# Graph attention on one core: last masks on GpSimd, residual from the transposed x, value copy on ScalarE, first mix's pieces reordered

### What is the reference?

```python
# T = N = 512 targets and neighbours, D = 128, 8 heads of 16
msg = h_neigh[None] + E[adj]                    # adj is 0 or 1
q = (x @ Wq.T + bq).reshape(T, 8, 16)
k = (msg @ Wk.T + bk).reshape(T, N, 8, 16)
v = (msg @ Wv.T + bv).reshape(T, N, 8, 16)
scores = einsum('bhd,bnhd->bhn', q, k) / 4
attn = softmax(where(adj == 0, -1e9, scores)); attn = where(adj == 0, 0, attn)
y = einsum('bhn,bnhd->bhd', attn, v).reshape(T, D) @ Wo.T + bo
out = layernorm(x + y)                          # per row, eps 1e-5
```

### Which lines change?

GpSimd masks shifted tiles 29 and 31 too; the two bias matmuls of these tiles and the two bias tiles that VectorE made for them go. The residual x + bo is made transposed, by GpSimd ahead of its first mask, from the x transposed that is loaded anyway, in place of one from rows of x after the last mask. The values are copied from PSUM by ScalarE without their bias bv; bv comes in through the turn of the mixed tile, which is now a float32 matmul with a matrix holding the identity and bv, and no longer a transpose. The guard against a sum of zero moves from VectorE's maximum into the copy of the mixed tile. The bias matmul of a head's first tile goes ahead of its score matmul. The first mix's pieces follow tiles 17, 21, 25, 27 in the order 0, 2, 1, 3. At the end ScalarE takes both roots ahead of its two normed tiles and issues the first store itself.

```diff
-POOL_TILES = tuple(range(1, 28, 2))
+POOL_TILES = tuple(range(1, 32, 2))
-MIX_AFTER = (19, 23, 25, 27)
+MIX_AFTER = (17, 21, 25, 27)
+MIX_CHUNKS = (0, 2, 1, 3)
...
-            sp.dma_start(bv_all[:], bv.to_broadcast([PARTS, D])).then_inc(bv_loaded, 16)
...
-            sp.dma_start(x_rows[:], x.rearrange("(t p) d -> p t d", p=PARTS)).then_inc(resid_loaded, 16)
-            sp.dma_start(bo_all[:], bo.to_broadcast([PARTS, D])).then_inc(resid_loaded, 16)
+            sp.dma_start(turn_in[:], turn_pack).then_inc(turn_loaded, 16)
...
                 stack(pool, pair, 5, stacked_by_pool[pair])
+            nc.gpsimd.tensor_scalar(resid_t[:], x_t, bo_col, None, ALU.add).then_inc(resid_ready, 1)
...
-            nc.gpsimd.tensor_tensor(resid[:], x_rows[:],
-                                    bo_all[:].unsqueeze(1).to_broadcast([PARTS, TILES, D]),
-                                    ALU.add).then_inc(resid_ready, 1)
...
+                masked_here = s not in POOL_TILES and s not in DVE_TILES
+                if masked_here and c == 0:
+                    nc.tensor.matmul(ps, identity_b[:], bias_cols[:, c, :], start=True, stop=False)
+                if c == 0:
+                    pe.wait_ge(max_rows_ready, h + 1)
...
-                    last = nc.tensor.transpose(ps[:, n * PARTS:(n + 1) * PARTS],
-                                               mixed[:, g, t * PARTS:(t + 1) * PARTS], identity)
+                    last = nc.tensor.matmul(ps[:, n * PARTS:(n + 1) * PARTS],
+                                            mixed[:, g, t * PARTS:(t + 1) * PARTS],
+                                            turn_in[:, g * PARTS:(g + 1) * PARTS], start=True, stop=True)
...
-                nc.tensor.matmul(y_ps[t], identity, resid[:, t, :], start=True, stop=False)
+                nc.tensor.matmul(y_ps[t], resid_t[:, t * PARTS:(t + 1) * PARTS], identity, start=True, stop=False)
...
-                for c, after in enumerate(MIX_AFTER):
+                for c, after in zip(MIX_CHUNKS, MIX_AFTER):
...
                     max_rows(h + 1)
+                    if h + 1 == VALUES_COPY_HEAD:      # 1
+                        act.wait_ge(v_projected, CHUNKS)
+                        nc.scalar.copy(values[:, :, :, 0:D_HEAD],
+                                       mix_ps[:].rearrange("p (c h d) -> p c h d", c=CHUNKS, h=N_HEADS)
+                                       ).then_inc(values_ready, 1)
...
-                nc.scalar.copy(mixed[:, 1, cols], mixed_ps[1][half]).then_inc(mixed_copied, 1)
+                nc.scalar.activation(mixed[:, 1, cols], mixed_ps[1][half], ACT.Identity,
+                                     bias=tiny_col).then_inc(mixed_copied, 1)
...
             take_root(0)
+            take_root(1)
             act.wait_ge(minus_mean_ready, 1)
             for t in range(2):
-                if t == 1:
-                    take_root(1)
...
+            act.wait_ge(normed_by_act, 2)
+            act.dma_start(out[0:T // 2, :].rearrange("(t p) d -> p t d", p=PARTS),
+                          normed[:, 0:2, :]).then_inc(stored, 16)
...
-                nc.vector.tensor_scalar(total[:, t, heads], ps[:, :, :, D_HEAD], TINY, None,
-                                        ALU.max).then_inc(total_ready, 1)
-                dve.wait_ge(total_ready, n + 1)
-                nc.vector.reciprocal(per_total[:, t, heads], total[:, t, heads]).then_inc(per_total_ready, 1)
+                nc.vector.reciprocal(per_total[:, t, heads], ps[:, :, :, D_HEAD]).then_inc(per_total_ready, 1)
...
-                if i == VALUES_AFTER:
-                    dve.wait_ge(v_projected, CHUNKS)
-                    dve.wait_ge(bv_loaded, 16)
-                    nc.vector.tensor_tensor(values[:, :, :, 0:D_HEAD],
...
-                if i == N_HEADS * TILES - 1:
-                    late_bias_of(1)
-                    late_bias_of(3)
...
             stats_of(1)
+            moments_of(1)
             per_deviation(0)
...
-            moments_of(1)
             per_deviation(1)
```

More of the change, by code:

```diff
@@ L56 @@
 SCORE_SCALE = float(D_HEAD) ** -0.5
-TINY = 1e-30
+TINY = 1e-20
 LARGEST = 3e38
@@ L61 @@
 EPS = 1e-5
-POOL_TILES = tuple(range(1, 28, 2))
+POOL_TILES = tuple(range(1, 32, 2))
 DVE_TILES = (20, 22, 24, 26)
 LEAD = 8
-MIX_AFTER = (19, 23, 25, 27)
+MIX_AFTER = (17, 21, 25, 27)
+MIX_CHUNKS = (0, 2, 1, 3)
 COPY_AFTER = 28
 TURN_FIRST_AT = 4
-VALUES_AFTER = 12
+VALUES_COPY_HEAD = 1
 BIAS_AFTER = 4
@@ L88, in graph_attention @@
     eye: bass.AP,
-    x: bass.AP,
     adj: bass.AP,
     adj_t: bass.AP,
-    bv: bass.AP,
-    bo: bass.AP,
+    turn_pack: bass.AP,
     out: bass.AP,
@@ L112, in sem @@
             return ctx.enter_context(nc.semaphore(name))
-        q_in = sb("q_in", [PARTS, T + D + 1 + FIRST_HEADS], fp32)
+        q_in = sb("q_in", [PARTS, T + D + 2 + FIRST_HEADS], fp32)
         k_in = sb("k_in", [PARTS, N + 2 * D + 3], fp32)
@@ L119, in graph_attention @@
         of_head = [q_in[:, T + D + 1 + h:T + D + 2 + h] for h in range(FIRST_HEADS)]
+        bo_col = q_in[:, T + D + 1 + FIRST_HEADS:T + D + 2 + FIRST_HEADS]
         h_t, wk_t, wv_t = k_in[:, 0:N], k_in[:, N:N + D], k_in[:, N + D:N + 2 * D]
@@ L123, in graph_attention @@
         identity = eye_in[:]
-        x_rows = sb("x_rows", [PARTS, TILES, D], fp32)
         adj_rows = sb("adj_rows", [PARTS, TILES, N], i32)
         adj_cols = sb("adj_cols", [PARTS, CHUNKS, T], i32)
-        bv_all = sb("bv_all", [PARTS, D], fp32)
-        bo_all = sb("bo_all", [PARTS, D], fp32)
+        turn_in = sb("turn_in", [PARTS, N_GROUPS * PARTS + 1], fp32)
+        tiny_col = turn_in[:, N_GROUPS * PARTS:N_GROUPS * PARTS + 1]
         identity_b = sb("identity_b", [PARTS, PARTS], bf16)
@@ L151, in graph_attention @@
         mixed = sb("mixed", [PARTS, N_GROUPS, T], fp32)
-        total = sb("total", [PARTS, TILES, N_HEADS], fp32)
         per_total = sb("per_total", [PARTS, TILES, N_HEADS], fp32)
@@ L155, in graph_attention @@
         attended_t = sb("attended_t", [PARTS, T], fp32)
-        resid = sb("resid", [PARTS, TILES, D], fp32)
+        resid_t = sb("resid_t", [PARTS, T], fp32)
         stats = sb("stats", [PARTS, TILES, 6], fp32)
@@ L179, in graph_attention @@
         eye_loaded = sem("eye_loaded")
-        bv_loaded = sem("bv_loaded")
-        resid_loaded = sem("resid_loaded")
+        turn_loaded = sem("turn_loaded")
         msg_ready = sem("msg_ready")
@@ L216, in graph_attention @@
         mixed_turned = sem("mixed_turned")
-        total_ready = sem("total_ready")
         per_total_ready = sem("per_total_ready")
@@ L271, in _ @@
             sp.dma_start(o_in[:], o_pack).then_inc(o_loaded, 16)
-            sp.dma_start(x_rows[:], x.rearrange("(t p) d -> p t d", p=PARTS)).then_inc(resid_loaded, 16)
-            sp.dma_start(bo_all[:], bo.to_broadcast([PARTS, D])).then_inc(resid_loaded, 16)
[L274 to L277, removed]
+            sp.dma_start(turn_in[:], turn_pack).then_inc(turn_loaded, 16)
+            sp.wait_ge(normed_ready, 2)
+            sp.dma_start(out[T // 2:T, :].rearrange("(t p) d -> p t d", p=PARTS),
+                         normed[:, 2:4, :]).then_inc(stored, 16)
             sp.wait_ge(stored, 32)
@@ L311, in _ @@
                 nc.gpsimd.tensor_tensor(words, words, adj_cols[:, c, :], ALU.mult).then_inc(edges_kept_by_pool, 1)
-            pool.wait_ge(edges_kept_by_pool, len(POOL_TILES))
-            pool.wait_ge(resid_loaded, 32)
-            nc.gpsimd.tensor_tensor(resid[:], x_rows[:],
-                                    bo_all[:].unsqueeze(1).to_broadcast([PARTS, TILES, D]),
-                                    ALU.add).then_inc(resid_ready, 1)
         @block.tensor
@@ L369, in col_tile @@
                 h, c = divmod(s, CHUNKS)
-                if c == 0:
-                    pe.wait_ge(max_rows_ready, h + 1)
                 if s == 0:
@@ L380, in col_tile @@
                     pe.wait_ge(bias_cols_ready, 1)
-                if s == POOL_TILES[-1] + 1:
-                    pe.wait_ge(bias_cols_ready, 3)
                 if s >= COL_BANKS:
@@ L385, in col_tile @@
                 ps = col_ps[:, s % COL_BANKS, :]
-                masked_later = s in POOL_TILES or s in DVE_TILES
+                masked_here = s not in POOL_TILES and s not in DVE_TILES
[3 more added lines that the diff above has]
+                    pe.wait_ge(max_rows_ready, h + 1)
                 last = nc.tensor.matmul(ps, keys[0:SHIFTED_ROWS, h, c * PARTS:(c + 1) * PARTS],
-                                        queries[0:SHIFTED_ROWS, h, :], start=True, stop=masked_later)
-                if not masked_later:
+                                        queries[0:SHIFTED_ROWS, h, :], start=not (masked_here and c == 0),
+                                        stop=not (masked_here and c > 0))
+                if masked_here and c > 0:
                     last = nc.tensor.matmul(ps, identity_b[:], bias_cols[:, c, :], start=False, stop=True)
@@ L417, in turn_mixed @@
             def turn_mixed(ps, g, tiles):
```

(28 more changed lines are left out.)

### Where does the old version spend its time?

One profiled execution on the slowest core, in us unless ns is written; L12 is line 12 of the kernel. 1 busy time (PEld: TensorE's weight loads), 2 busy tenths in 40 slices (PEclk: granted clock), 3 DMA queues, 4 the chain that ended last, 5 costly groups with the idle time before them and its releaser, 6 DMA issues.

```text
span 52.9 us, 885 instructions
## 1 busy us (share of the span) xinstructions
PE 45.6 (86%) x262; PEld 19.5 (37%) x262; DVE 39.4 (75%) x112; ACT 32.7 (62%) x58; POOL 28.2 (53%) x29
## 2 busy tenths in 40 slices
PE   1999989999999999798999999999999998896000
PEld 1322542544445342133324223322234764594000
DVE  2003498798969999999999998969999980629620
ACT  4500049860939869979999976966979954151600
POOL 1994476466000788787787878867869800000000
PEclk9999999999999999999999999999999999999965
DMA  0599997237888534435300000000000000000033
GB/s 0 95 414 292 344 406 281 54 99 199 237 170 302 151 106 109 112 90 169 100 0 0 0 12 0 0 0 6 0 0 0 0 0 12 0 0 0 0 102 97
DMA packets 4644, 5.23 MB, mean 99 GB/s; under 512 B 656, under 2 KB 3216, under 8 KB 4640
## 3 DMA queue, kind: packets, MB, share of 16 engines
q1 hardware_dynamic: 4320, 4.72, 29.6%
q0 software_dynamic: 160, 0.33, 2.1%
q10 hardware_dynamic: 160, 0.13, 0.9%
HBM read 3.35 MB, written 0.26 MB: 68 GB/s over the span
## 4 chain that ended last, share of the span: by engine, by line
PE 53%; DVE 25%; issue 12%; ACT 3%; DVEq 1%; ACTq 0%
DVE masked L646 15%; PE row_ps L350 13%; PE mix_ps L412 8%; PE col_ps L387 6%; PE row_ps L412 6%; PE misc_ps L323 5%; PE col_ps L447 4%; PE misc_ps L364 3%; PE col_ps L328 2%; DVE stats L680 2%; PE col_ps L390 2%; DVE q_whole L600 1%; DVE neg_max L634 1%; DVE neg_max L646 1%; ACT parts L522 1%
## 5 line engine op out<-in xcount | busy, mean ns | idle before, releaser
L311 POOL TENSOR_TENSOR probs<-probs,adj_cols 128x512 int32<-128x512 int32 x14 | 18.4, 1311 | 9.2 <-DMA adj_cols<-adj_t 4.7
L646 DVE CUSTOM_DVE_ANT_0 masked<-row_ps,bias_rows 128x512 bf16<-128x512 f32 x32 | 20.7, 686 | 2.1 <-PE row_ps L350 2.1
L552 ACT ACTIVATE probs<-col_ps 128x512 f32<-128x512 f32 x32 | 18.0, 599 | 4.4 <-PE col_ps L390 2.1
L387 PE MATMUL col_ps<-stacks 98*128 98x512 bf16 x32 | 11.9, 383 | 0.4 <-ACT stacks L545 0.2
L350 PE MATMUL row_ps<-stacks 96*128 96x512 bf16 x26 | 9.5, 382 | 0.2 <-DVE neg_max L646 0.2
L350 PE MATMUL row_ps<-k_whole,q_first 128*128 128x512 f32 x12 | 6.0, 607 | 0.1
L670 DVE SCALAR_TENSOR_TENSOR probs<-probs,adj_cols 128x512 f32<-128x512 f32 x4 | 5.7, 1488 | 0.0
L387 PEld LDWEIGHTS col_ps<-stacks 98*128 98x128 bf16 x32 | 3.1, 97 | 6.3 <-ACT stacks L545 2.9
L390 PE MATMUL col_ps<-bias_cols,identity_b 128*128 128x512 bf16 x14 | 5.3, 380 | 0.0
L545 ACT CAST stacks<-misc_ps 2x512 bf16<-2x512 f32 x8 | 4.6, 578 | 0.4
L350 PEld LDWEIGHTS row_ps<-stacks 96*128 96x128 bf16 x26 | 2.5, 97 | 6.1 <-DVE neg_max L646 3.9
(11 more groups left out here) (76 smaller groups left out, 51.1 us busy)
## 6 DMA issues: line engine op xcount, KB each, us to landing
stacks<-parts SPq DMA_DIRECT2D x18, 64.0 KB, 2.1
adj_rows<-adj SPq DMA_DIRECT2D x4, 256.0 KB, 5.2
adj_cols<-adj_t SPq DMA_DIRECT2D x4, 256.0 KB, 4.9
k_in<-k_pack SPq DMA_DIRECT2D x1, 385.5 KB, 3.6
q_in<-q_pack SPq DMA_DIRECT2D x1, 321.5 KB, 3.1
stacks<-parts POOLq DMA_DIRECT2D x4, 64.0 KB, 2.1
x_rows<-x SPq DMA_DIRECT2D x1, 256.0 KB, 2.9
out<-normed SPq DMA_DIRECT2D x2, 128.0 KB, 1.9
```

The lines of the kernel that those rows point to most:

```text
L311: nc.gpsimd.tensor_tensor(words, words, adj_cols[:, c, :], ALU.mult).then_inc(edges_kept_by_pool, 1)
L387: last = nc.tensor.matmul(ps, keys[0:SHIFTED_ROWS, h, c * PARTS:(c + 1) * PARTS], queries[0:SHIFTED_ROWS, h, :], start=True, stop=masked_l ...
L552: nc.scalar.activation(probs[:, h, c, :], col_ps[:, s % COL_BANKS, :], ACT.Exp, scale=SCORE_SCALE).then_inc(exps_done, 1)
L646: nc.vector.tensor_tensor_reduce(out=masked[:, i % MASKED_SLOTS, :], in0=row_ps[:, i % ROW_BANKS, :], in1=bias_rows[:, t, :], scale=-1.0, ...
```

### How fast was the old version?

| | |
|---|---|
| time, median of 3 (lowest, highest) | 54.37 us (54.25, 55.0) |
| the profiled execution's own time, and its span | 54.67 us, 52.9 us |
| busy: TensorE, VectorE, ScalarE, GpSimd | 45.6, 39.4, 32.7, 28.2 us |
| chain that ended last | PE 53%, DVE 25%, issue 12%, ACT 3% |
| GpSimd's masks (L311), 14 tiles | 1311 ns each |
| VectorE's cut of the maxima (L634), 8 | 371 ns each |

### What was predicted before the run?

No single engine bounds the loop: the chain follows VectorE's row maxima until about 29 us, then TensorE until about 44 us, then short steps. Terms -0.4 - 0.3 + 0.5 + 0.35 + 0.2 - 0.2 - 0.35 = -0.2 us; forecast 54.0 us, range 53.1 to 54.9.

### Did it help?

Run time went up by 3.6%.

| | before | after |
|---|---|---|
| time, median (lowest, highest) | 54.69 us (54.25, 55.36), 4 runs | 56.09 us (55.62, 56.4), 4 runs |
| ratio to before, 95% interval | | 1.0364 (1.0293 to 1.0436): slower |
| profiled execution: time, span | 54.67 us, 52.9 us | 56.08 us, 54.3 us |

The medians are over all runs, and a fourth run of the kernel before (55.36 us) has moved its median from 54.37 us; the ratios and their intervals leave out the slow runs, those over 1.5% above the fastest of their kernel, so that a ratio can differ from the quotient of two medians (here 1.0256).

The account below looks back on a forecast made before the run.

Parts of the forecast that it names:

- the first mix's pieces, put two tiles earlier: Loop: moving the first mix's pieces two tiles earlier lets TensorE use gaps it has before 29 us; 0.3 us gained.
- The masks of tiles 29 and 31: Ahead of the second mix: GpSimd's masks of these tiles should end before the mix's last piece asks for them; no cost counted.
- The early residual: Loop start: GpSimd's residual, ending near 14.1 us, delays VectorE's first cut of the maxima and everything behind; about 0.5 us lost.
- The reading that a cut waits for whatever GpSimd does: Loop start: VectorE's first cut, at 13.31 us, should wait until GpSimd's residual ends near 14.1 us.
- The value copy on ScalarE: Loop: VectorE loses the 0.68 us value addition, ScalarE copies instead, partly in idle time; 0.4 us gained.
- The turn: Tail: the first turn doubles its passes, four of 0.11 us more behind a wait for ScalarE; 0.35 us lost.
- the dropped maximum: Tail: VectorE no longer takes the maximum against a sum of zero; 0.2 us gained.
- the added passes of the second turn: Tail: the first half of the second turn costs 0.2 us more.
- The tail, 0.35 us gained: End: second root before the normed tiles removes most of VectorE's 0.46 us wait, and two queues take the stores; 0.35 us gained.
- The way to the slower side that the prediction named: Loop: residual delays the first cut by 0.8 us and early pieces starve ScalarE and VectorE; 55.5 us; slower by over 2%: 0.10.

### Why was the prediction wrong?

The prediction forecast 54.0 us (53.1 to 54.9), a change within 2%; the kernel takes 56.09 us, 3.6% more by the ratio. The main cause is the place of the first mix's first two pieces. With these alone put back behind tiles 19 and 23 the changed kernel took 55.04 us, 0.6% more than before the change, for 3.6%. With the turns of the mixed tiles put back as transposes as well, and so without the bias bv, it took 54.73 us, the time of the kernel before. Moved to 17 and 21 in the kernel before, and nothing else changed, they made it take 57.05 us, 4.0% more (1.9 to 6.0%), though there the larger part, 1.55 us, came ahead of the second mix from late masks of VectorE, which the changed kernel does not show.

- **The step that failed: the first mix's pieces, put two tiles earlier, were to fill gaps that TensorE has before 29 us, for a gain of 0.3 us.** It counted TensorE's idle time and did not ask what ScalarE has to do while a piece runs; nor did the pieces lie in those gaps, as they began at 28.51 and 32.46 us. Behind tiles 19 and 23 a head is through, its successor's maxima have been turned, and ScalarE copies them while TensorE mixes for 1.0 us. Behind 17 and 21 ScalarE runs dry during the piece (1.09 and 0.89 us), and the exponential and the copy come afterwards, with TensorE standing still, 0.31 us twice. From the copy of head 4's maxima to the exponential of tile 28 this is 12.46 us for 11.87 us: 0.59 us lost in place of 0.3 us gained. With the pieces behind 18 and 22 the trace has 12.38 us, so in this stretch the distance is not what counts; the copy beside the piece is. (The time of that kernel, 56.07 us, is too uncertain to tell this from a loss half way between.) A further 0.27 us of the pieces' place comes in the second mix, told next. By the times the place costs 1.05 us in the medians (3.0% by the ratios); what lies beyond these 0.86 us the traces don't place.
- **The masks of tiles 29 and 31 were to end before the second mix's last piece asks for them.** This failed too: tile 29 belongs to the second piece, not to the last. In the changed kernel the cause is the same as above: GpSimd waited 1.21 and 1.04 us for late exponentials and then had five masks back to back, four of them beside VectorE's own masks. The timeline of the changed kernel:

```profile
32.27 2.69 POOL L307 TENSOR_TENSOR probs<-probs,adj_cols 128x512 int32<-128x512 int32 x2 [1.21 <-ACT probs L547]
36.00 8.29 POOL L307 TENSOR_TENSOR probs<-probs,adj_cols 128x512 int32<-128x512 int32 x5 [1.04 <-ACT probs L547]
```

  The mask of tile 29 ended at 42.86 us and TensorE's weight loads for the piece that needs it began at 42.98 us. The second mix's first half took 3.56 us for 3.30. With the pieces back at 19 and 23 it took 3.29 us, with both added masks still on GpSimd. But the slower turn hid them there: with the turns as transposes as well, the second mix began 0.60 us sooner, waited 0.30 us for the mask of tile 29, and its first half took 3.79 us. So with a cheap turn the added masks hold the mix even without late exponentials. No run puts these masks back to TensorE alone, so what they cost by themselves stays open.
- **The early residual, priced at 0.5 us,** cost about 0.1 us: the first cut of the maxima took 0.26 us for 0.17, in the middle of the 1.59 us that GpSimd worked on the residual. The reading that a cut waits for whatever GpSimd does was too wide; it held for the multiplication of the masks (1.12 us beside a mask that had begun 0.17 us before).
- **The value copy on ScalarE, 0.4 us:** about right as far as can be seen. From the first row tile to the copy of head 4's maxima the changed kernel needs 0.47 us less, the residual's cost included; no run separates the copy from the bias matmul that now goes ahead of a head's first score. The 0.59 us lost right behind this stretch take it back.
- **The turn:** 0.35 us was foreseen ahead of the second mix, 0.39 us came. Behind it the dropped maximum (0.2 us) was to balance the added passes of the second turn (0.2 us), and nearly did: from the turn's start to VectorE's first step behind it is 0.72 us for 0.45, and VectorE's steps are 0.20 us shorter. Yet 0.29 us came: ScalarE's copy of a half with a bias took 0.48 us of the chain for 0.38, and from the end of that copy to the turn it is 0.25 us for 0.14. The last 0.11 us stay when the turns are transposes again, and no run shows their reason. Put back by itself the turn gained only 0.17 us, within the spread of the runs, since the second mix then waited 0.65 us for a mask.
- **The tail, 0.35 us gained:** the order of the roots gave 0.39 us (1.88 for 2.27 us from the first statistics to VectorE's first normed tile), and the end gave 0.39 us back. The two stores of the changed kernel, issued 0.11 us apart on two queues, landed in 2.2 and 2.3 us; in the kernel before, issued one behind the other on one queue, they took 1.9 us each. No run put the stores back alone, so this last price is read from the traces.
- **The way to the slower side that the prediction named,** 55.5 us, joined two things: a residual that delays the first cut by 0.8 us, which did not come (0.1 us), and early pieces starving ScalarE and VectorE, which was the right mechanism; that half was given too little weight and not enough time.

The Trainium skill, page "SBUF — State Buffer", section "Who interferes with whom", says that a VectorE instruction with two SBUF inputs contends with a GpSimd instruction that reads SBUF, that the port pair they share is an exclusive lock, and that issue order decides who blocks. The traces agree where GpSimd multiplies (0.79 and 1.12 us for a cut that takes 0.17 us alone). They do not agree for the residual, which GpSimd had begun at 13.18 us, ahead of the cut at 13.65 us: by that rule the cut would have waited until 14.77 us, and it had ended by 13.91 us; the measurement decides.

### What carries over to other kernels?

When a long block of work is put between the tiles of a pipeline, ask of each other engine what it has to do while the block runs, above all the one whose result the next group of tiles begins with: put the block where that step runs beside it, not simply where its own engine has gaps. Two starts that are delayed a little can bunch an off-path engine's work (here five masks in a row) until the engine on the path waits for it. And a saving is worth what the wait behind it leaves: the cheaper turn let the second mix begin 0.6 us sooner, but the mix then waited for a mask of GpSimd, 0.65 us with the pieces early and 0.30 us with them back, and the copy of its first half came only 0.03 and 0.10 us sooner.

### What did the runs show of the hardware that was not expected?

- A cut of the maxima with two SBUF operands took 0.17 us alone, 1.12 us when a mask multiplication of GpSimd had begun 0.17 us before it, but 0.26 us in the midst of GpSimd's addition of a column to a 128x512 tile (1.59 us). The two GpSimd operations differ in kind, type and number of inputs; no run shows which of these decides.
- Which of the first two came at head 1 differed between executions: the first mask began 0.47 us behind the cut in the kernel before, 0.24 us behind it in the changed kernel, and 0.17 us ahead of it in two of the other profiled kernels, the changed kernel with the pieces back at 19 and 23 and the kernel before with the pieces at 17 and 21. These two copied head 1's maxima 0.9 us later, counted from the first row tile, and at head 4's copy 0.92 and 0.61 us of it were left. One execution of each kernel is profiled, so how often this happens in the other runs is not known; it may be a good part of their spread.
- VectorE's masks and bias tiles slowed beside GpSimd's: two bias tiles took 1.84 us for 0.75, a mask of VectorE 1.75 to 1.77 us for 0.68, and GpSimd's mask 1.54 to 1.82 us for 1.27.
